# A gated recurrence ordered by one list of events, with gates in halves and copies on ScalarE

## The diff under test

The events of the recurrence come from one list, written out. The projections are split into events (turn, in, sg), ScalarE's sigmoid of the convolution is an event of its own (sc), and gate and scan are events of one half of a batch each; the gates are made in the order b, a, c instead of a, b, c. ScalarE takes the copies of the turned rows out of PSUM (turn and router) from VectorE, and makes the convolution's last tap with its bias out of the projection's PSUM bank; VectorE adds the other two taps. The addition of u behind the product with c leaves GpSimd: the output product takes u as further terms (20 matmuls for a batch in place of 12). The convolution's result and the turned rows have two buffers.

```diff
--- before.py
+++ after.py
@@ -162,29 +162,17 @@
 
 
 
-
-
-    head = {0: [("z", 0), ("in", 0), ("normed", 0)], 1: [("conv", 0), ("normed", 1)], 2: [("normed", 2)],
-            3: [("normed", 3)]}
-    plan = plan_after_experts(0, lambda b: head[b])
-    for b in range(B + 1):
-        if b + 1 < B:
-            plan += [("z", b + 1), ("in", b + 1)]
-        if b < B:
-            plan += [("u", b)]
-        if b >= 1:
-            plan += [("out", b - 1)]
-        if b < B:
-            plan += [("gate", b)]
-        if b + 1 < B:
-            plan += [("conv", b + 1)]
-        if b >= 1:
-            plan += [("x3", b - 1), ("router", b - 1)]
-        if b < B:
-            plan += [("scan", b)]
-        if b >= 1:
-            plan += [("logits", b - 1), ("rank", b - 1), ("scatter", b - 1)]
-    return plan
+    return [
+        ("sum", 0), ("sum", 1), ("z", 0), ("turn", 0), ("in", 0), ("normed", 0), ("z", 1), ("turn", 1), ("sum", 2),
+        ("conv", 0), ("sc", 0), ("sg", 0), ("in", 1), ("u", 0), ("z", 2), ("turn", 2), ("conv", 1), ("sc", 1), ("sg", 1),
+        ("gate", 0, 0), ("normed", 1), ("u", 1), ("sum", 3), ("gate", 0, 1), ("scan", 0, 0), ("normed", 2), ("z", 3),
+        ("in", 2), ("sg", 2), ("scan", 0, 1), ("turn", 3), ("conv", 2), ("gate", 1, 0), ("sc", 2), ("u", 2), ("out", 0),
+        ("gate", 1, 1), ("scan", 1, 0), ("x3", 0), ("router", 0), ("normed", 3), ("in", 3), ("sg", 3), ("conv", 3),
+        ("scan", 1, 1), ("logits", 0), ("gate", 2, 0), ("sc", 3), ("u", 3), ("rank", 0), ("scatter", 0), ("out", 1),
+        ("gate", 2, 1), ("scan", 2, 0), ("x3", 1), ("router", 1), ("scan", 2, 1), ("logits", 1), ("gate", 3, 0),
+        ("rank", 1), ("scatter", 1), ("out", 2), ("gate", 3, 1), ("scan", 3, 0), ("x3", 2), ("router", 2),
+        ("scan", 3, 1), ("logits", 2), ("rank", 2), ("out", 3), ("scatter", 2), ("x3", 3), ("router", 3), ("logits", 3),
+        ("rank", 3), ("scatter", 3)]
 
 
 def build(nc, x_in, ca_in, ct_in, cb_in, wp0_in, wp1_in, out):
@@ -201,7 +189,11 @@
     order += [(1, *e) for e in final if e[0] == "sum"]
     place_of = {e: k + 1 for k, e in enumerate(order)}
 
-    turn = {e: k + 1 for k, e in enumerate(e for e in middle if e[0] in ("in", "router", "logits", "rank"))}
+    turn = {e: k + 1 for k, e in enumerate(e for e in middle if e[0] in ("turn", "router", "logits", "rank"))}
+
+    copied = {e: k + 1 for k, e in enumerate(e for e in turn if e[0] in ("turn", "router"))}
+    took = {e: k + 1 for k, e in enumerate(e for e in turn if e[0] in ("logits", "rank"))}
+    event6 = list(turn)
 
     xs = [nc.dram_tensor(f"regions_{l}", ((E + 1) * REGION, DW), F32, kind="Internal").ap() for l, E in ((0, E0), (1, E1))]
     ys = [nc.dram_tensor(f"returned_{l}", (B * S, D), F32, kind="Internal").ap() for l in range(2)]
...
@@ -335,14 +327,8 @@
             names = "abc"[:len(dims)]
             return v.rearrange(f"p ({' '.join(names)}) -> p {' '.join(names)}", **{k: d for k, d in zip(names, dims)})
 
-        pj = rec(2, NC, PJ)
-        sg = rec(2, NC, S)
-        uu = rec(2, NC, S)
-        ga = rec(2, NC, S)
-        gb = rec(2, NC, S)
-        gc = rec(2, NC, S)
-        cv = rec(NC, S)
-        sc = rec(NC, S)
+        pj, cv, sg, uu, ga, gb, gc = (rec(2, NC, S) for _ in range(7))
+        xns = (xnT[:, 0:S], t2[:, :])
         assert rec_at[0] <= REC
 
         s_x = [sem(f"s_xin{k}") for k in range(2)]
@@ -656,17 +649,14 @@
                         eng.wait_ge(s_uf, NC * b + c + 1)
                         eng.wait_ge(s_rsg, NC * b + c + 1)
                         eng.tensor_tensor(uu[:, r, c, :], uu[:, r, c, :], sg[:, r, c, :], ALU.mult).then_inc(s_u, 1)
-                elif kind == "gate":
-                    for c in range(NC):
-                        eng.wait_ge(s_ract, 3 * (NC * b + c) + 2)
-                        eng.tensor_tensor(gb[:, r, c, :], gb[:, r, c, :], uu[:, r, c, :], ALU.mult).then_inc(s_bu, 1)
                 elif kind == "scan":
-                    for c in range(NC):
-                        eng.wait_ge(s_scan, NC * b + c + 1)
-                        eng.wait_ge(s_ract, 3 * (NC * b + c) + 3)
-                        eng.tensor_tensor(ga[:, r, c, :], ga[:, r, c, :], gc[:, r, c, :], ALU.mult).then_inc(s_cy, 1)
-                        eng.wait_ge(s_cy, 2 * (NC * b + c) + 1)
-                        eng.tensor_tensor(ga[:, r, c, :], ga[:, r, c, :], uu[:, r, c, :], ALU.add).then_inc(s_cy, 1)
+                    c = half_of[0]
+                    n = NC * b + c
+                    eng.wait_ge(s_ract, 3 * n + 1)
+                    eng.tensor_tensor(gb[:, r, c, :], gb[:, r, c, :], uu[:, r, c, :], ALU.mult).then_inc(s_bu, 1)
+                    eng.wait_ge(s_scan, n + 1)
+                    eng.wait_ge(s_ract, 3 * n + 3)
+                    eng.tensor_tensor(ga[:, r, c, :], ga[:, r, c, :], gc[:, r, c, :], ALU.mult).then_inc(s_cy, 1)
             results(1, NT1)
             for kind, b in final:
                 if kind == "sum":
@@ -739,42 +729,48 @@
 
             router_exp(0, E0)
             experts(0, NT0, F0, ACT.Silu)
-            for kind, b in middle:
+            for kind, b, *half_of in middle:
                 r = b % 2
-                if kind == "in":
+                if kind == "turn":
                     eng.wait_ge(s_cr, 16)
+                    eng.wait_ge(s_turn, turn[("turn", b)])
+                    if b >= 2:
+                        eng.wait_ge(s_rp, 2 * NC * (b - 1))
+                    eng.activation(xns[r], bank[6], ACT.Identity, bias=R("beta1"), scale=R("gamma1")).then_inc(s_copied, 1)
+                elif kind == "in":
+                    eng.wait_ge(s_cwb, NC)
                     for c in range(NC):
                         eng.wait_ge(s_rp, 2 * NC * b + c + 1)
                         if b >= 2:
-                            eng.wait_ge(s_conv, NC * (b - 2) + c + 1)
-                        eng.activation(pj[:, r, c, 2:2 + S], bank[c][:, :], ACT.Identity, bias=R("bin", c, 1))\
-                           .then_inc(s_rpe, 1)
+                            eng.wait_ge(s_uf, NC * (b - 2) + c + 1)
+                        eng.activation(pj[:, r, c, :], bank[c], ACT.Identity, bias=R("bin", c, 1)).then_inc(s_rpe, 1)
+                        eng.activation(cv[:, r, c, :], bank[c], ACT.Identity, bias=cwb[:, c:c + 1],
+                                       scale=R("cw", 3 * c + 2, 1)).then_inc(s_rpe, 1)
+                elif kind == "sg":
                     for c in range(NC):
                         eng.wait_ge(s_rp, 2 * NC * b + NC + c + 1)
                         if b >= 2:
                             eng.wait_ge(s_u, NC * (b - 2) + c + 1)
-                        eng.activation(sg[:, r, c, :], bank[NC + c][:, :], ACT.Sigmoid, bias=R("bin", NC + c, 1))\
+                        eng.activation(sg[:, r, c, :], bank[NC + c], ACT.Sigmoid, bias=R("bin", NC + c, 1))\
                            .then_inc(s_rsg, 1)
-                elif kind == "conv":
+                elif kind == "sc":
                     for c in range(NC):
                         eng.wait_ge(s_conv, NC * b + c + 1)
-                        if b >= 1:
-                            eng.wait_ge(s_uf, NC * (b - 1) + c + 1)
-                        eng.activation(sc[:, c, :], cv[:, c, :], ACT.Sigmoid, bias=R("cb", c, 1)).then_inc(s_rs, 1)
+                        eng.activation(pj[:, r, c, :], cv[:, r, c, :], ACT.Sigmoid, bias=R("cb", c, 1)).then_inc(s_rs, 1)
                 elif kind == "gate":
-                    for c in range(NC):
-                        for q, (dst, f, bias) in enumerate(((ga, ACT.Sigmoid, "ba"), (gb, ACT.Sigmoid, "bb"),
-                                                            (gc, ACT.Tanh, "bc"))):
-                            eng.wait_ge(s_rg, 3 * (NC * b + c) + q + 1)
-                            if b >= 2:
-                                if q == 0:
-                                    eng.wait_ge(s_ro, b - 1)
-                                if q == 1:
-                                    eng.wait_ge(s_scan, NC * (b - 2) + c + 1)
-                                if q == 2:
-                                    eng.wait_ge(s_cy, 2 * (NC * (b - 2) + c) + 1)
-                            eng.activation(dst[:, r, c, :], bank[4 + (3 * (NC * b + c) + q) % 2][:, :], f,
-                                           bias=R(bias, c, 1)).then_inc(s_ract, 1)
+                    c = half_of[0]
+                    for q, (dst, f, bias) in enumerate(((gb, ACT.Sigmoid, "bb"), (ga, ACT.Sigmoid, "ba"),
+                                                        (gc, ACT.Tanh, "bc"))):
+                        v = 3 * (NC * b + c) + q
+                        eng.wait_ge(s_rg, v + 1)
+                        if b >= 2:
+                            eng.wait_ge(*((s_scan, NC * (b - 2) + c + 1), (s_ro, b - 1), (s_cy, NC * (b - 2) + c + 1))[q])
+                        eng.activation(dst[:, r, c, :], bank[4 + v % 2], f, bias=R(bias, c, 1)).then_inc(s_ract, 1)
```

(119 more changed lines are left out.)

## The program it belongs to

```python
D_MODEL, INNER, K = 128, 256, 3
xn = _layernorm(x, gamma, beta)
proj = xn @ W_in + b_in
projected, gate = jnp.split(proj, 2, axis=-1)
...
conv_out = lax.conv_general_dilated(conv_in, conv_w, (1,), [(K - 1, 0)], feature_group_count=INNER, ...)
conv_out = jnp.swapaxes(conv_out + conv_b[None, :, None], 1, 2)
u = jax.nn.silu(conv_out) * jax.nn.sigmoid(gate)
a = jax.nn.sigmoid(u @ Wa + ba)
b = jax.nn.sigmoid(u @ Wb + bb)
c = jnp.tanh(u @ Wc + bc)
def step(state, abu):
    a_t, b_t, c_t, u_t = abu
    state = a_t * state + b_t * u_t
    return (state, c_t * state + u_t)
...
return residual + y @ Wo + bo
```

## Baseline

| what | value |
|---|---|
| time, median of 3 runs | 643.29 us (634.32 to 646.75) |
| profiled execution | 642.63 us, span 640.8 us |
| busy over the span: PE, DVE, ACT, POOL | 475.2, 372.7, 247.1, 287.7 us |
| mean granted TensorE clock | 0.857 of full speed |
| busy from 440 to 550 us: PE, DVE, ACT, POOL | 70.2, 56.7, 23.3, 49.2 us |

### Its profile

The page is one execution under the profiler, slowest core; times in us unless marked ns, Lnnn a source line. Parts: engine busy times, 40 slices in busy tenths (PEclk is TensorE's granted clock), DMA queues, the critical chain, the costliest instruction groups (busy, mean ns, idle before and its releaser), DMA issues. The chain is left out here.

```text
span 640.8 us, 10289 instructions
## 1 busy us (share of the span) xinstructions
PE 475.2 (74%) x3035; PEld 327.7 (51%) x3035; DVE 372.7 (58%) x886; ACT 247.1 (39%) x486; POOL 287.7 (45%) x332
## 2 busy tenths in 40 slices
PE   4889999999999998986679974277666565287810
PEld 3466566666666666564369861134343435176610
DVE  2545767677867775762535537754748443445545
ACT  1134566666666667671025531241313030133300
POOL 3331275347554733403227653243554543257742
PEclk9855999999999999998679995596869796589965
DMA  9999999999000000003012109000000000012222
GB/s 322 191 190 182 349 190 190 184 189 182 15 18 2 1 6 14 1 1 125 13 36 59 53 23 353 1 1 1 0 18 0 17 1 18 29 45 71 62 66 65
DMA packets 69384, 52.55 MB, mean 82 GB/s; under 512 B 3238, under 2 KB 67501, under 8 KB 68704
## 3 DMA queue, kind: packets, MB, share of 16 engines
q1 hardware_dynamic: 66592, 47.83, 35.9%
q0 software_dynamic: 2752, 4.23, 2.0%
HBM read 21.41 MB, written 32.06 MB: 83 GB/s over the span
## 5 line engine op out<-in xcount | busy, mean ns | idle before, releaser
L692 ACT ACTIVATE arena<-banks 128x512 f32<-128x512 f32 x128 | 76.4, 597 | 100.6 <-PE banks L853 100.3
L853 PE MATMUL banks<-ca,work 128*128 128x128 f32 x512 | 86.9, 295 | 17.6 <-ACT arena L692 15.2
L685 ACT ACTIVATE work<-banks,nmax 128x512 f32<-128x512 f32 x128 | 80.6, 685 | 14.4 <-DVE nmax L1225 14.2
L853 PEld LDWEIGHTS banks<-ca,work 128*128 128x128 f32 x512 | 56.7, 147 | 55.7 <-issue 46.0
L1225 DVE TENSOR_REDUCE nmax<-banks 128x2 f32<-128x1024 f32 x64 | 78.4, 1224 | 2.2
L616 POOL DMA_INDIRECT returned<-work,back x54 | 62.3, 1153 | 38.6 <-DVE work L1357 19.6
L731 ACT ACTIVATE work<-banks,arena 128x128 f32<-128x128 f32 x156 | 46.1, 366 | 83.4 <-PE banks L971 70.3
L837 PE MATMUL banks<-arena 32*128 32x512 f32 (+3 forms) x256 | 64.4, 461 | 0.0
L826 PEld LDWEIGHTS banks<-arena 32*128 32x128 f32 x256 | 43.8, 195 | 34.5 <-issue 24.0
L826 PE MATMUL banks<-arena 32*128 32x128 f32 x256 | 58.0, 307 | 1.5 <-DVE corr L1308 0.9
L1344 DVE COPY arena<-arena 128x642 f32 (+1 forms) x54 | 33.5, 620 | 37.1 <-DVE work L1357 19.1
(11 more groups left out here) (191 smaller groups left out, 805.7 us busy)
## 6 DMA issues: line engine op xcount, KB each, us to landing
regions<-zeros SPq DMA_DIRECT2D x24, 1032.0 KB, 18.5
arena<-wp_in SPq DMA_DIRECT2D x1, 4624.0 KB, 24.9
arena<-wp_in SPq DMA_DIRECT2D x1, 4494.0 KB, 15.6
arena<-regions SPq DMA_DIRECT2D x54, 64.5 KB
arena<-ct_in SPq DMA_DIRECT2D x1, 2048.0 KB, 9.7
xa<-returned SPq DMA_DIRECT2D x8, 256.0 KB, 4.0
arena<-cb_in SPq DMA_DIRECT2D x1, 1667.0 KB, 7.8
ca<-ca_in SPq DMA_DIRECT2D x1, 1098.0 KB, 5.4
```

The source lines that it names most:

```text
L685: eng.activation(prob[:, r, :], bank[r], ACT.Exp, bias=nmax[:, s % 2, jj:jj + 1]).then_inc(s_exp, 1)
L692: eng.activation(probT[:, v % 2, j0 + jj, :, i % 2 * P:(i % 2 + 1) * P], PT.rearrange("p (t q) -> p t q", t=TB), ACT.Copy).then_inc(s_pTs, 1)
L853: mm = eng.transpose(PT[:, t * P:(t + 1) * P], prob[:, 2 * (s % 2) + jj, t * P:(t + 1) * P], ident)
```

## Expected

The prediction took no engine as full and the recurrence as bound by the order in which each engine takes its events. Gains of 9 + 15 + 1 = 25 us, less 3, gave 22 us off 643.3: 621 us, range 608 to 634 us.

## Timing with the edit

Change in run time: -2.8%.

| | before | after |
|---|---|---|
| median | 643.09 us (634.32 to 646.75, 10 runs) | 621.48 us (617.73 to 631.9, 10 runs) |
| profiled execution | 642.63 us, span 640.8 us | 619.47 us, span 617.6 us |
| VectorE, ScalarE, GpSimd busy, whole span | 372.7, 247.1, 287.7 us | 357.2, 257.1, 274.2 us |
| the recurrence: first sum to last rank | 162.2 us | 147.1 us |
| ahead of it | 386.4 us | 378.0 us |

The ratio of after to before is 0.9718 (95% interval 0.966 to 0.9776), so the changed kernel is 2.8% faster. The recurrence is 15.1 us shorter in the trace (a length by trace always runs from the first sum of batch 0, L1397 before and L1393 after, to the start of the last rank's result on VectorE, L1135 and L1131). Behind it nothing moved: 92.2 us before, 92.6 us after.

A forecast was written before the change was run, and what follows sets the result against it.

The forecast's parts named there:

- The first step, the start: Start of the recurrence: u of batch 0 follows its convolution closely, first gates 9 us earlier, postponed work falling into VectorE's idle time.
- The second step, the rounds: Rounds between batches' gates: with halves, scan and products run under gates; 27 us per round for 32.3, 15 us over three.
- The third step, the tail: End of the recurrence, up to the last residual: one addition and half a scan go, eight matmuls come; 1 us gained at most.
- The 3 us taken off: VectorE and GpSimd in the recurrence: they slow each other when they overlap more, so 3 us less gain.

## Looking back

### Why the prediction had the time right and the cause wrong

The time and the direction were right: 621 us forecast, 621.48 us measured, in a range of 608 to 634 us. The reasons behind it were largely wrong, and that the number fitted is luck: the part of the kernel that the change touches gained 15.1 us of the 22 us forecast.

**The main cause.** The recurrence, the stretch between the two mixtures, shrank by 15.1 us (162.2 to 147.1 us), and what shortened it is the set of changed instructions: the convolution's last tap and the copies moved from VectorE to ScalarE, with second buffers and b as the first gate (9.4 us together), and the addition of u moved from GpSimd into the output product (5.6 us). The new order of the events as it stands, with GpSimd's product of b and u at its new place, brought nothing net. The changed kernel walked in the order of before, with the product of b and u at its old place, takes 147.2 us for the recurrence and 622.09 us in all. Built up from the kernel before, the four parts are:

| part | recurrence, us |
|---|---|
| kernel before | 162.2 |
| last tap and both copies on ScalarE, second buffers, b as first gate | -9.4, to 152.8 |
| u added in the output product | -5.6, to 147.2 |
| the new list of events, gates and scans in halves | -8.2, to 139.0 |
| product of b and u moved into the scan event | +8.1, to 147.1 |

Each line is the difference of two traces, one for each kernel. The fastest executions of the five kernels, 634.3, 623.8, 618.6, 614.2 and 617.7 us, give steps of the same signs: -10.5, -5.2, -4.4 and +3.5 us, so the last two may be about half of what the traces say. Of the 9.4 us, the router's copy alone, moved in the kernel before, gave 3.8 us (158.4 us); the rest wasn't taken apart further. Of the 5.6 us, 3.1 us are the gates of batch 3, which ran in part at a granted clock of 0.50 in the one trace (13.64 us) and at 1.00 in the other (10.57 us). The parts aren't independent: in the new order the moved tap and copies are worth 7.6 us (154.7 us with them back on VectorE), and the addition in the output product costs 4.1 us (143.0 us with it back on GpSimd).

**How the moved work pays.** VectorE was busy 94.8 us in the recurrence before and 79.5 us after. About 9.9 us of that is work that left: four copies of 0.81 us, four of 0.69 us and eight taps of 0.49 us. Much of the rest is instructions that take longer beside GpSimd's. VectorE's rows of the kernel before, in the choice of experts for batch 0:

```profile
463.95 0.98 DVE L1119 TENSOR_TENSOR own<-pick,sm 128x56 f32<-128x56 f32 x1
464.97 1.35 DVE L1122 TENSOR_TENSOR_SCAN upto_tile<-run,own 128x70 f32<-128x70 f32 x1
```

and GpSimd's at that time, a product with c and the addition of u:

```profile
463.56 1.26 POOL L667 TENSOR_TENSOR arena<-arena 128x512 f32<-128x512 f32 x1
464.89 1.26 POOL L669 TENSOR_TENSOR arena<-arena 128x512 f32<-128x512 f32 x1
```

The scan of 70 elements ended 0.17 us behind that addition. In the changed kernel, where no addition follows, the same two instructions take far less:

```profile
451.38 0.26 DVE L1115 TENSOR_TENSOR own<-pick,sm 128x56 f32<-128x56 f32 x1
451.67 0.30 DVE L1118 TENSOR_TENSOR_SCAN upto_tile<-run,own 128x70 f32<-128x70 f32 x1
```

The Trainium skill, in "SBUF — State Buffer", section "SBUF: two separate sides", calls the pair of ports that VectorE and GpSimd share an exclusive lock: a VectorE instruction with two inputs in SBUF and a GpSimd instruction that reads SBUF don't share it, the later one waits. The two scan rows agree: 1.35 us where it began 0.08 us behind the addition, and 0.30 us without one. That each slowed row of the recurrence comes from this wasn't tried.

How much is it in all? An estimate: take the shortest duration of each kind of instruction in the same recurrence, and add up what VectorE's instructions took beyond it. That gives 19.0 us in the kernel before, 11.5 us with the tap and copies on ScalarE in the order of before, and 7.3 us with u in the output product as well. But it is 14.5 us in the changed kernel, and 17.1 us in the shortest of all, the changed kernel with the product of b and u early. So less slowing goes with the gain in the order of before only. In the new list much of it is back, in the normalisations, and the recurrence is no longer for it.

**The first step, the start: right in size, and worth nothing alone.** The prediction gave 9 us for u and the first gates of batch 0 coming before the sums and normalisations of the others. They came 9.6 us earlier (22.6 us into the recurrence for 32.2). But in the kernel before, with this alone changed, the first gates came 7.5 us earlier, the second gates came 61.4 us in for 60.7, and the recurrence took 163.6 us. The sentence that the postponed work would fall into VectorE's idle time is the step that failed: there, VectorE stood idle for 9.67 us ahead of a postponed normalisation, which waited for GpSimd's deviations (the factors that the rows are scaled by) behind two products of b and u, and the next convolution came behind it, 9 us later than before.

**The second step, the rounds: 13 us for 15, from a wrong base and at the wrong mark.** The prediction took 32.3 us for each of the three rounds and said 27. But 32.3 us was the longest of them: before, the rounds took 28.5, 32.3 and 29.4 us, 90.2 us in all, so 27 us each would have been a gain of 9 us. From the first gates of batch 0 to those of batch 3 the time fell from 90.2 to 77.2 us (19.5, 27.7 and 30.0 us). And in the new order the first gate half of batch 3 starts with more work still ahead of the end: the rank of batch 1 and the output product of batch 2. From the first gates of batch 0 to the last residual the gain was 117.6 to 112.2 us, only 5.4 us.

**The third step, the tail: wrong.** The prediction had 1 us of gain, for one addition and half a scan less. From the gates of batch 3 to the last residual it took 35.0 us for 27.5, a loss of 7.6 us with unrounded times. 4.8 us of it is TensorE's time for that rank and output product, which stood ahead of this mark before. The 24 gate matmuls of batch 3 took 13.2 us for 12.3 (the first half 7.89 us for 7.11, both in part at a granted clock of 0.50), and the output product of batch 3, with its 20 matmuls for each 12 before, 6.6 us for 5.4. From the residual on it was 12.3 us in both.

**What it didn't see.** GpSimd's product of b and u moved from the gate event into the scan event, and so behind the scatter and the deviations of other batches. With it back in the gate event the recurrence took 139.0 us for 147.1, and the whole 615.01 us. And u now waits for the output product two batches back, since that product reads it: 11.3 us of VectorE's waits. The move of the tap and the copies to ScalarE, in the largest part of the gain, stood in no term of the sum at all. The 3 us taken off for VectorE and GpSimd slowing each other pointed the wrong way: by the estimate above VectorE's instructions took 19.0 us beyond their shortest durations before, and 14.5 us after.

**Why the sum fitted.** By luck. The forecast was 22 us in the recurrence, and it gained 15.1 us there (9.6 and 13.0 gained, 7.6 lost, to rounding). The medians differ by 21.6 us; the ratio of 0.9718 gives 18.1 us of 643.1. The rest of the 21.6 us isn't the recurrence's. The two profiles differ by 8.4 us ahead of it (386.4 us for 378.0), in instructions that the change leaves alone, and the time of each kernel scatters by as much.

### What to carry to other kernels

Where each engine walks one list in order, an event that starts earlier has gained nothing until the event that ends the stage does: compare first-to-last, since half-batch events move the marks in between. Before crediting a new order, run the new instructions in the old order, and the old instructions in the new one; here one list was worth 8.2 us by trace and one product placed behind a scatter took 8.1 us of it back. Before work is postponed into idle time, look what each of its parts on other engines stands behind: here a normalisation put off on VectorE waited 9.67 us for its deviations on GpSimd. And take the length of all rounds together as the base, not one of them.

### What the runs showed that was not expected

- In the kernel before, moving one 0.7 us copy behind the scans or onto another engine ended the 15.9 us that VectorE waited for it and brought 3.1 and 3.8 us by trace. The scans' wait for GpSimd rose from 6.6 to 19.8 us in the first of the two.
- In the profile before, TensorE's granted clock was 0.50 of full speed (1.2 GHz) from 30 to 60 us of the span while it was busy 84 to 92% of the time; in the profile after it was 0.72 from 30 to 40 us and then 1.00 (2.4 GHz). The change touches nothing that runs there. The six profiles with the old list had 0.73 to 0.76 over the first 60 us and the four with the new list 0.94, but that alone doesn't tie it to the list: 0.2 of the clock over 60 us is 0.02 over a whole execution, an estimate, and the kernel before has executions with a mean clock of 0.88 as well as of 0.86. Whether the list has anything to do with it stays open.
- Four normalisations of 128x128 on VectorE took 3.05 us beside two GpSimd products of 1.26 us each and 1.12 us elsewhere.
